# Local layers: 128-row transposes split into pairs of 64-row transposes, fixed PSUM banks, another order

## The chip, the cores and the metric

The kernel runs on one core of one Trainium2 chip. The metric is the device time of one execution in microseconds (us); a comparison takes the median of several executions. A profile of one execution tells what each engine did and when: TensorE (PE, with its weight loads shown apart as PEld), VectorE (DVE), ScalarE (ACT), GpSimd (POOL) and the DMA queues that SyncE (SP) feeds.

## What is computed

The program is a tower of layers over 2 x 1024 tokens, 256 wide. The change lies in its last part alone, six local transformer layers (`_L1_ffn_ref`), cut here to what matters:

```python
def local_attention(q, k, v):           # windows of 64 tokens
    ...                                 # bk2, bv2: the window before and the own one, 128 keys
    sim = jnp.einsum('bhwie,bhwje->bhwij', bq, bk2) * QK_SCALE
    sim = jnp.where(mask, -jnp.finfo(sim.dtype).max, sim)
    attn = jax.nn.softmax(sim, -1)
    out = jnp.einsum('bhwij,bhwje->bhwie', attn, bv2)
    ...
def attn_layer(x, Wqkv, qs, ksc, Wo):   # 16 heads of 64
    q, k, v = jnp.split(x @ Wqkv, 3, -1)
    q = l2norm(q) * qs
    k = l2norm(k) * ksc
    q = q * cos * scale + rotate_half(q) * sin * scale
    k = k * cos * inv + rotate_half(k) * sin * inv
    return local_attention(q, k, v).transpose(...) @ Wo
def ffn_layer(x, g, bln, W1, b1, W2, b2):
    xn = (x - mu) / jnp.sqrt(var + 1e-05) * g + bln
    a, gate = jnp.split(xn @ W1 + b1, 2, -1)
    return a * jax.nn.gelu(gate, approximate=False) @ W2 + b2
for i in range(DEPTH):                  # 6
    x = attn_layer(shift_tokens(x), Wqkv[i], q_scale[i], k_scale[i], Wo[i]) + x
    x = ffn_layer(shift_tokens(x), ln_g[i], ln_b[i], W1[i], b1[i], W2[i], b2[i]) + x
```

## The kernel before

`local_layers` cuts the tokens into 16 tiles of 128. Each engine runs the same loop: 6 layers of 16 steps, and six more steps to drain. In step t the engines work on several tiles at once: tile t (its transpose and the q projection), t-1 (k and v projections, rotary products), t-2 (queries and keys turned, scores, mask), t-3 (softmax, probabilities turned, product with the values, output projection), t-4 (residual, norm) and t-5 (the feed-forward part). Which job follows which on an engine is written out by hand in that engine's function `step`. An engine takes its jobs strictly in that order; a job waits on semaphores for its inputs and for the buffers that it overwrites. `raw`, `rot`, `swp` and `probs` exist once, so the tile behind must wait until the one ahead has let go of them.

What the change touches:

- **Turning.** TensorE turns a block by a product with the identity (`pe.transpose`); the block is the loaded weight, the identity is streamed. `transpose_q` (L2395) and `transpose_k` (L2405) each turn 8 blocks of 128x128 per tile (two heads wide, 128 tokens), in two halves of 4; `transpose_p` (L2435) turns 16 (one head each), in four quarters q = 0 to 3. That is 32 per step.
- **Takers.** DVE copies the turned queries out of PSUM (`take_q`, L2748), ACT the keys (`take_k`, L2612), both share the probabilities (`take_p`, L2774 on DVE, L2604 on ACT).
- **Neighbours on TensorE.** `scores` (L2426) works on 64x64 tiles of the array, four side by side; `weigh` (L2454) on 128x64 tiles, two side by side; all others on the whole array: `project` (L2385), `ffn_in` (L2489, L2493), `ffn_out` (L2504), `project_out` (L2465), `transpose_x` (L2371), `transpose_xn` (L2474). In the program an ordinary fp32 product gives two records of the trace, a transpose one.
- **PSUM.** Banks 0 to 3 are a ring for 13 wide jobs a step (`W_JOBS`), banks 4 to 6 a ring for 12 turned ones (`T_JOBS`), bank 7 holds the two narrow ones. A job takes the ring's next bank, and `area_free` has it wait until the job that held that bank last has been taken out.
- **POOL** multiplies the rotated halves (`swapped`, L2294), raises norms to the power -1/2 (`invert_norms`, L2304, `invert_deviation`, L2324), makes the rotary table (`rotate_part`, L2286), divides the probabilities by their sums (`normalise_probs`, L2330), adds a bias (`add_bias`, L2311) and, in the last layer alone, adds the residual of the whole tower (`add_residual`, L2318), which waits for `finish` on DVE.

Of the kernel before, what the change touches and what calls it, by code (L numbers as in the profile page):

```python
# [12 lines left out]
P = 128  # L13
D = 256
# [4 lines left out]
QT = SEQ // P  # L19
# [1937 lines left out]
def local_layers(c, spilled, ahead):  # L1957

    nc, ins = c.nc, c.ins
    with ExitStack() as ctx:  # L1960
# [61 lines left out]
        qt_done, kt_done, qt_taken, kt_taken = some("qt_done"), some("kt_done"), some("qt_taken"), some("kt_taken")  # L2022
# [3 lines left out]
        p_done, p_taken = some("p_done", 4), some("p_taken", 4)  # L2026
# [7 lines left out]
        W_JOBS = [("k", 0, 1), ("f", 2, 5), ("k", 1, 1), ("f", 0, 5), ("f", 1, 5), ("s", 0, 2), ("s", 2, 2), ("s", 1, 2), ("s", 3, 2), ("v", 1, 1), ("q", 0, 0), ("q", 1, 0), ("v", 0, 1)]  # L2034
        T_JOBS = [("x", 0, 0), ("qt", 0, 2), ("p", 0, 3), ("qt", 1, 2), ("kt", 1, 2), ("kt", 0, 2), ("p", 3, 3), ("p", 1, 3), ("p", 2, 3), ("o", 0, 3), ("o", 1, 3), ("xn", 0, 4)]
        W_BANKS, T_BANKS = 4, 3
        NARROW_JOBS = [("w2", 0, 5), ("wo", 0, 3)]
# [11 lines left out]
        def area_free(pe, jobs, kind, index, n, banks=1):  # L2049

            at = [(k, x) for k, x, _ in jobs].index((kind, index))
            t, back = n + jobs[at][2], 0
            for _ in range(8 * len(jobs)):
                at -= banks
                while at < 0:
                    at, back = at + len(jobs), back + 1
                k, x, lag = jobs[at]
# [8 lines left out]
        def bank_of(jobs, banks, first, kind, index, j):  # L2066

            at = [(k, x) for k, x, _ in jobs].index((kind, index))
            return c.PS[:, first + (len(jobs) * (j + jobs[at][2]) + at) % banks, :]

        def wide(kind, index, j):
            return bank_of(W_JOBS, W_BANKS, 0, kind, index, j)

        def turned(kind, index, j):
            return bank_of(T_JOBS, T_BANKS, W_BANKS, kind, index, j)

        def score_bank(q, j):

            return wide("s", q, j).rearrange("p (i k) -> p i k", i=4)
# [25 lines left out]
        with nc.Block() as block:  # L2105
# [162 lines left out]
            def _(pool):  # L2268
# [64 lines left out]
                def step(t, i, l):  # L2333
                    t2, t3, t4, t5, t6 = (stage(t, i, l, lag) for lag in (2, 3, 4, 5, 6))
                    if t3:
                        invert_norms(t3)
                    if t3:
                        swapped(t3, 1, 1)
                    if t3:
                        swapped(t3, 1, 0)  # L2340
                    if t2:
                        rotate_part(t2)
                    if t4:
                        normalise_probs(t4, 0)
                    if t4:
                        normalise_probs(t4, 1)
                    if t4:
                        normalise_probs(t4, 3)
                    if t4:
                        normalise_probs(t4, 2)  # L2350
                    if t5:
                        add_bias(t5)
                    if t2:
                        swapped(t2, 0, 0)
                    if t5:
                        invert_deviation(t5)
                    if t2:
                        swapped(t2, 0, 1)
# [5 lines left out]
            def _(pe):  # L2364
                def transpose_x(tile):
                    n, j, ly = tile
                    area_free(pe, T_JOBS, "x", 0, n, T_BANKS)
                    bank = turned("x", 0, j)
# [5 lines left out]
                def project(tile, kind, half):  # L2374
                    n, j, ly = tile
                    w = "qkv".index(kind)
                    area_free(pe, W_JOBS, kind, half, n, W_BANKS)
# [4 lines left out]
                    for k in range(DC):  # L2382
                        at = (j % 4) * P + 1 - k
                        rhs = (wqk[:, w, k, half * CH:(half + 1) * CH] if w < 2 else wv[:, k, half * CH:(half + 1) * CH])
                        mm = pe.matmul(wide(kind, half, j), xT[:, k, at:at + P], rhs, start=(k == 0), stop=(k == DC - 1))  # L2385
# [639 lines left out]
```

## Time and profile before

| | us |
|---|---|
| median of 3 executions (4022.85 to 4025.42) | 4024.27 |
| span of the profiled execution | 4021.8 |
| TensorE busy in it | 3913.3 (97%) |
| DVE / ACT / POOL busy | 2987.0 / 2685.2 / 2150.0 |
| first and last `transpose_x` of the local layers | 1178.3 and 3904.9 |

TensorE's rows overlap, because products are pipelined: a row's duration reaches past the start of the next. The cost of a group of products is therefore read as the start of the next group less its own start. A copy out of PSUM, an addition or a multiplication on another engine is read by its duration.

### The profile page before, as it was taken

How to read it: one execution, taken by the hardware profiler on the slowest of the kernel's cores; microseconds unless marked ns; L12 is line 12 of the kernel's file. 1: busy time of each engine (PE TensorE's matmuls, PEld its weight loads, DVE VectorE, ACT ScalarE, POOL GpSimd, SP SyncE). 2: the span in 40 equal slices, each digit the busy share in tenths (PEclk: the TensorE clock that was granted, in tenths of full speed). 3: DMA queues.
4: the chain of work that ended last, by engine and by line, in shares of the span. 5: the costliest groups of instructions: out<-in, count | busy, mean ns of one | idle time of the engine just before them, and what ended most of it. 6: DMA issues, size and time to landing. Idle time of an engine off the chain costs nothing.

```text
span 4021.8 us, 95883 instructions
## 1 busy us (share of the span) xinstructions
PE 3913.3 (97%) x32396; PEld 2815.8 (70%) x32396; DVE 2987.0 (74%) x5305; ACT 2685.2 (67%) x7154; POOL 2150.0 (53%) x1351
## 2 busy tenths in 40 slices
PE   8999999999689999999999999999999999999998
PEld 4666546666346777777777777777777777777777
DVE  6888558886778777777777777777777777777775
ACT  3777537776647666677767667676766767666775
POOL 2000010000138777777777777777777777776764
PEclk8999989999799999999999999999999999999999
DMA  6111143220130001110012000120011100111110
GB/s 165 44 47 42 21 126 78 56 52 21 63 124 22 19 23 44 39 43 19 23 53 55 22 18 21 53 54 19 22 45 39 44 18 22 52 55 26 24 25 22
DMA packets 103125, 177.24 MB, mean 44 GB/s; under 512 B 27140, under 2 KB 61728, under 8 KB 102560
## 3 DMA queue, kind: packets, MB, share of 16 engines
q1 hardware_dynamic: 101920, 169.54, 15.7%
q8 instruction: 247, 4.05, 0.4%
q0 software_dynamic: 768, 2.10, 0.3%
q14 instruction: 190, 1.56, 0.1%
HBM read 94.77 MB, written 23.07 MB: 29 GB/s over the span
## 4 chain that ended last, share of the span: by engine, by line
PE 69%; POOL 0%; DVE 0%; issue 0%; ACT 0%; POOLq 0%; ACTq 0%; DVEq 0%
PE PS L2385 24%; PE PS L2489 11%; PE PS L2465 8%; PE PS L2504 7%; PE PS L2454 5%; PE PS L2426 5%; PE PS L2435 4%; PE PS L2405 2%; PE PS L2395 2%; PE PS L2493 1%; PE PS L2474 1%; PE PS L2371 1%; POOL rinv L2304 0%; DVE rot L2740 0%; POOL swp L2294 0%
## 5 line engine op out<-in xcount | busy, mean ns | idle before, releaser
L2385 PE MATMUL PS<-B,xT 128*128 128x512 f32 x2304 | 1055.2, 594 | 1.5 <-POOL hidden L2275 1.5
L2330 POOL TENSOR_TENSOR probs<-probs,prob_recip 128x512 f32<-128x512 f32 x384 | 569.1, 1484 | 394.3 <-DVE prob_recip L2769 394.3
L1014 DVE TENSOR_REDUCE maxima<-PS 128x1 f32<-128x512 f32 x1024 | 632.3, 680 | 110.9 <-PE PS L848 110.5
L2385 PEld LDWEIGHTS PS<-B,xT 128*128 128x128 f32 x2304 | 424.0, 191 | 384.0 <-issue 373.7
L978 ACT ACTIVATE probs<-PS 128x512 f32<-128x512 f32 x1024 | 520.2, 602 | 155.6 <-PE PS L862 155.0
L2294 POOL TENSOR_TENSOR swp<-raw,table 128x512 f32<-128x512 f32 x384 | 611.2, 1602 | 3.8 <-DVE ss L2711 3.7
L2640 ACT ACTIVATE probs<-probs,neg 128x128 f32<-128x128 f32 x1536 | 596.7, 401 | 7.1 <-DVE neg L2763 6.0
L2304 POOL TENSOR_TENSOR rinv<-ssm,power 128x32 f32<-128x32 f32 x96 | 524.5, 5463 | 3.1 <-DVE ssm L2718 2.3
L2489 PE MATMUL PS<-xnT,B 128*128 128x128 f32 x3840 | 475.4, 275 | 0.9 <-issue 0.9
L2489 PEld LDWEIGHTS PS<-xnT,B 128*128 128x128 f32 x3840 | 451.5, 192 | 2.2 <-issue 2.1
L848 PE MATMUL PS<-k_stack,q_stack 112*128 112x512 f32 (+1 forms) x1024 | 429.9, 441 | 8.0 <-PEq L715 5.2
L862 PE MATMUL PS<-q_stack,k_stack 128*128 128x512 f32 x1024 | 393.3, 415 | 2.1 <-ACT probs L978 2.1
L832 POOL COPY v_head<-B 128x256 f32 (+1 forms) x64 | 25.3, 404 | 685.9 <-PE PS L873 646.6
L2740 DVE TENSOR_TENSOR rot<-rot,rinv 128x1024 f32<-128x1024 f32 x192 | 334.2, 1740 | 30.1 <-POOL rinv L2304 30.1
L2465 PE MATMUL PS<-B,oT 128*128 128x256 f32 x1536 | 347.4, 379 | 0.6 <-DVE X L2836 0.6
L2465 PEld LDWEIGHTS PS<-B,oT 128*128 128x128 f32 x1536 | 291.6, 190 | 80.3 <-issue 44.5
L2754 DVE TENSOR_TENSOR probs<-PS,maskf 128x512 f32<-128x512 f32 x384 | 263.2, 686 | 110.2 <-PE PS L2454 110.0
L2748 DVE COPY qT<-PS 128x512 f32<-128x512 f32 x192 | 132.6, 691 | 275.1 <-PE PS L2395 275.0
L2631 ACT ACTIVATE oT<-PS 128x512 f32<-128x512 f32 x192 | 114.8, 598 | 298.3 <-PE PS L2454 298.3
L2588 ACT ACTIVATE raw<-PS 128x512 f32<-128x512 f32 x384 | 229.9, 599 | 124.6 <-PE PS L2385 111.8
L2640 ACT ACTIVATION_READ_ACCUMULATOR probs<-probs,neg 128x1 f32 x1536 | 307.2, 200 | 0.0
L2324 POOL TENSOR_TENSOR rstd<-vare,power 128x1 f32<-128x1 f32 x96 | 137.9, 1436 | 311.7 <-DVE vare L2808 311.7
(281 smaller groups left out, 7343.4 us busy)
## 6 DMA issues: line engine op xcount, KB each, us to landing
V_window<-V SPq DMA_DIRECT2D x180, 256.0 KB, 2.9
B<-in_L_ffn_Wqkv SPq DMA_DIRECT2D x18, 1024.0 KB, 5.6
B<-in_L_ffn_W SPq DMA_DIRECT2D x18, 640.0 KB, 4.7
q_stack<-spin_qk SPq DMA_DIRECT2D x128, 80.0 KB
k_stack<-spin_qk SPq DMA_DIRECT2D x128, 80.0 KB
tok_qk<-H SPq DMA_DIRECT2D x32, 256.0 KB
q_stack<-tok_qk SPq DMA_DIRECT2D x128, 64.0 KB, 2.7
k_stack<-tok_qk SPq DMA_DIRECT2D x128, 64.0 KB, 2.7
```

What stands on the lines that cost most here:

```text
L848: pe.matmul(SM(r, k), qs[0:KMAX, r, q * P:(q + 1) * P], ks[0:KMAX, r, half * CH:(half + 1) * CH], start=True, stop=True).then_inc(sm_done, 1)
L862: pe.matmul(ST(r, k), ks[:, r, (k // 2) * P:(k // 2 + 1) * P], qs[:, r, (k % 2) * CH:(k % 2 + 1) * CH], start=True, stop=True).then_inc(st ...
L978: act.activation(probs[:, k // 2, (k % 2) * CH:(k % 2 + 1) * CH], ST(r, k), ACT.Exp).then_inc(exp_done, 1)
L1014: dve.tensor_reduce(maxima[:, k // 2, k % 2:k % 2 + 1], SM(r, k), AX.X, ALU.max).then_inc(sm_maxed, 1)
L2294: pool.tensor_tensor(swp[:, w, :, a:a + LD // 2], raw[:, w, :, b:b + LD // 2], table[:, j % 2, 2 + w, a:a + LD // 2].rearrange("p (o d) -> ...
L2304: pool.tensor_tensor(rinv[:, :], ssm[:, :], power[:, :], ALU.pow).then_inc(S["inv_ready"], 1)
L2330: pool.tensor_tensor(view, view, psr[:, 4 * q:4 * q + 4].rearrange("p (h o) -> p h o", o=1) .to_broadcast([P, 4, P]), ALU.mult).then_inc(p ...
L2385: mm = pe.matmul(wide(kind, half, j), xT[:, k, at:at + P], rhs, start=(k == 0), stop=(k == DC - 1))
L2465: mm = pe.matmul(ATT, oT[:, j % 2, k * P:(k + 1) * P], wo[:, k, :], start=(k == 0), stop=(k == PAIRS - 1))
L2489: mm = pe.matmul(bank[:, at * P:(at + 1) * P], w1[:, w, k, f * P:(f + 1) * P], xnT[:, k, :], start=(k == 0), stop=(k == DC - 1), skip_grou ...
L2640: ins_ = act.activation(probs[:, h, :], src, ACT.Exp, bias=neg[:, h:h + 1], accum_out=psum_[:, h:h + 1])
L2740: dve.tensor_tensor(rot[:, w, :, :], rot[:, w, :, :], rinv[:, w * LH:(w + 1) * LH].rearrange("p (h o) -> p h o", o=1).to_broadcast([P, LH, ...
```

## The change

Queries, keys and probabilities are turned in pairs: rows 0 to 63 of a block in one transpose, rows 64 to 127 in another, each on its own 64-row half of the array and into its own PSUM bank (`tile_size` [64, 128]). Each turned half is 64 columns wide. There are 64 such transposes a step in place of 32, in 4 jobs in place of 8; a job now turns all 8 pairs of heads of q or of k, or 8 heads of probabilities, and fills two banks, one for each 64-token half v. The takers copy one bank each, for one v and all heads of it: as many copies of as many elements as before, written in pieces of 64. Each of the 25 wide and turned jobs of a step has a PSUM bank of its own choice out of 0 to 6, written in a table. The `step` of TensorE, ACT, DVE and POOL is in another order; SP's is unchanged.

```diff
-        W_JOBS = [("k", 0, 1), ("f", 2, 5), ("k", 1, 1), ("f", 0, 5), ("f", 1, 5), ("s", 0, 2), ("s", 2, 2), ("s", 1, 2), ("s", 3, 2), ("v", 1, 1), ("q", 0, 0), ("q", 1, 0), ("v", 0, 1)]
...
-        W_BANKS, T_BANKS = 4, 3
...
+        JOBS = [("k", 1, 1, 5), ("k", 0, 1, 6), ("f", 2, 5, 3), ("qt", 0, 2, 5), ("qt", 1, 2, 1), ("f", 0, 5, 0), ("x", 0, 0, 5), ("f", 1, 5, 4), ("p", 0, 3, 5), ("p", 1, 3, 1), ("kt", 0, 2, 3), ("kt", 1, 2, 6), ("p", 2, 3, 0), ("p", 3, 3, 2), ("o", 0, 3, 5), ("o", 1, 3, 0), ("s", 0, 2, 6), ("s", 1, 2, 1), ("s", 2, 2, 5), ("s", 3, 2, 3), ("q", 1, 0, 3), ("q", 0, 0, 6), ("v", 1, 1, 0), ("v", 0, 1, 1), ("xn", 0, 4, 6)]
...
-        def bank_of(jobs, banks, first, kind, index, j):
...
-            return c.PS[:, first + (len(jobs) * (j + jobs[at][2]) + at) % banks, :]
...
+        def bank_of(kind, index):
+
+            return c.PS[:, [b for k, x, _, b in JOBS if (k, x) == (kind, index)][0], :]
...
-                def transpose_q(tile, half):
-                    n, j, ly = tile
-                    area_free(pe, T_JOBS, "qt", half, n, T_BANKS)
-                    bank = turned("qt", half, j)
+                def transpose_q(tile):
+
+                    n, j, ly = tile
+                    for v in range(2):
+                        area_free(pe, JOBS, "qt", v, n)
                     pe.wait_ge(rotated[0], n + 1)
-                    for i in range(4):
-                        pair = 4 * half + i
-                        mm = pe.transpose(bank[:, i * P:(i + 1) * P], rot[:, 0, 2 * pair:2 * pair + 2, :].rearrange("p h d -> p (h d)"), c.ident[:, :])
-                    mm.then_inc(qt_done[half], 1)
...
+                    pe.sem_inc(S["pe_settled"], 1)
+                    for pair in range(PAIRS):
+                        for v in range(2):
+                            rows = slice(v * WINDOW, (v + 1) * WINDOW)
+                            mm = pe.transpose(bank_of("qt", v)[:, pair * WINDOW:(pair + 1) * WINDOW],
+                                              rot[rows, 0, 2 * pair:2 * pair + 2, :].rearrange("p h d -> p (h d)"), c.ident[rows, rows])
+                    mm.then_inc(qt_done, 1)
...
+                def transpose_p(tile, u):
+
+                    n, j, ly = tile
+                    for v in range(2):
+                        area_free(pe, JOBS, "p", 2 * u + v, n)
+                    for w in range(2):
+                        pe.wait_ge(probs_ready[2 * u + w], n + 1)
+                    pe.sem_inc(S["pe_settled"], 1)
+                    for i in range(8):
+                        for v in range(2):
+                            rows = slice(v * WINDOW, (v + 1) * WINDOW)
+                            mm = pe.transpose(bank_of("p", 2 * u + v)[:, i * WINDOW:(i + 1) * WINDOW], probs[rows, 8 * u + i, :], c.ident[rows, rows])
+                    mm.then_inc(p_done[u], 1)
...
+                def take_p(tile, u, v):
+                    n, j, ly = tile
+                    dve.wait_ge(p_done[u], n + 1)
+                    dve.tensor_copy(probs[:, 8 * u:8 * u + 8, v * WINDOW:(v + 1) * WINDOW],
+                                    bank_of("p", 2 * u + v).rearrange("p (i t) -> p i t", i=8)).then_inc(p_taken[2 * u + v], 1)
...
```

`transpose_k` and `take_k` change as `transpose_q` does, `take_q` as `take_p`. The order is seen in the built programs. First TensorE, in a step in the middle of the layers, from the last projections of one step up to the scores, before:

```order
L2371 MATMUL PS<-ident,X 128x128 x2
L2489 MATMUL PS<-xnT,B 128x128 x4
L2493 MATMUL PS<-xnT,w_tail 106x128 x2
L2395 MATMUL PS<-ident,rot 128x128 x4
L2385 MATMUL PS<-B,xT 128x512 x2
L2435 MATMUL PS<-ident,probs 128x128 x4
L2489 MATMUL PS<-xnT,B 128x128 x8
L2395 MATMUL PS<-ident,rot 128x128 x4
L2405 MATMUL PS<-ident,rot 128x128 x8
L2489 MATMUL PS<-xnT,B 128x128 x8
L2435 MATMUL PS<-ident,probs 128x128 x12
L2426 MATMUL PS<-kT,qT 64x128 x32
```

The same stretch of TensorE after the change, up to the first products with the values (L2378 is `project`, L2496 and L2500 `ffn_in`, L2391, L2405 and L2442 the turning of q, k and probabilities, L2364 `transpose_x`, L2461 `weigh`):

```order
L2378 MATMUL PS<-B,xT 128x512 x4
L2496 MATMUL PS<-xnT,B 128x128 x4
L2500 MATMUL PS<-xnT,w_tail 106x128 x2
L2391 MATMUL PS<-ident,rot 128x64 x16
L2496 MATMUL PS<-xnT,B 128x128 x8
L2364 MATMUL PS<-ident,X 128x128 x2
L2496 MATMUL PS<-xnT,B 128x128 x8
L2442 MATMUL PS<-ident,probs 128x64 x16
L2405 MATMUL PS<-ident,rot 128x64 x16
L2442 MATMUL PS<-ident,probs 128x64 x16
L2461 MATMUL PS<-probs,V_window 64x64 x2
```

The turned jobs now stand as one run of q alone and one run of p, k, p, and `weigh` comes straight behind the second p, ahead of the scores; both k projections stand ahead of `ffn_in`, and `transpose_x` behind the turning of q.

Second POOL, one step of the last layer, before:

```order
L2318 TENSOR_TENSOR H_back<-H_back,X 128x256
L2304 TENSOR_TENSOR rinv<-ssm,power 128x32
L2294 TENSOR_TENSOR swp<-raw,table 128x16x32 x2
L2286 TENSOR_TENSOR table<-base,s_350 128x256
L2330 TENSOR_TENSOR probs<-probs,prob_recip 128x512 x4
L2311 TENSOR_TENSOR AB<-A,b_348 128x256
L2294 TENSOR_TENSOR swp<-raw,table 128x16x32
L2324 TENSOR_TENSOR rstd<-vare,power 128x1
L2294 TENSOR_TENSOR swp<-raw,table 128x16x32
```

And after (L2311 is `add_residual`, L2297 `invert_norms`, L2279 `rotate_part`, L2287 `swapped`, L2323 `normalise_probs`, L2304 `add_bias`, L2317 `invert_deviation`):

```order
L2311 TENSOR_TENSOR H_back<-H_back,X 128x256
L2297 TENSOR_TENSOR rinv<-ssm,power 128x32
L2279 TENSOR_TENSOR table<-base,s_350 128x256
L2287 TENSOR_TENSOR swp<-raw,table 128x16x32
L2323 TENSOR_TENSOR probs<-probs,prob_recip 128x512
L2287 TENSOR_TENSOR swp<-raw,table 128x16x32
L2323 TENSOR_TENSOR probs<-probs,prob_recip 128x512
L2304 TENSOR_TENSOR AB<-A,b_348 128x256
L2287 TENSOR_TENSOR swp<-raw,table 128x16x32 x2
L2323 TENSOR_TENSOR probs<-probs,prob_recip 128x512 x2
L2317 TENSOR_TENSOR rstd<-vare,power 128x1
```

The four divisions of probabilities, which stood together ahead of `add_bias` and two `swapped`, are now spread, and the last two of them stand behind those; the table stands ahead of `swapped`.

## Rows read from the trace of the kernel before

**Rows 1.** The page: shares of the chain that ended last, by engine

```profile
PE 69%; POOL 0%; DVE 0%; issue 0%; ACT 0%; POOLq 0%; ACTq 0%; DVEq 0%
```

**Rows 2.** Busy time by stretch: start:end, length, PE, PEld, DVE, ACT, POOL, PEclk, DMA

```profile
1400.00:1800.00 400.00, 399.89 (x3462) 301.97 (x3461) 297.15 (x514) 278.96 (x823) 292.86 (x164) 1.00 0.14 37
```

**Rows 3.** Timeline of TensorE over one step: start, duration, engine, line, operation, count

```profile
1999.85 0.38 PE L2371 MATMUL PS<-ident,X 128*128 128x128 f32 x2
...
2001.40 0.60 PE L2395 MATMUL PS<-ident,rot 128*128 128x128 f32 x4
2001.83 1.88 PE L2385 MATMUL PS<-B,xT 128*128 128x512 f32 x4
...
2006.21 1.04 PE L2405 MATMUL PS<-ident,rot 128*128 128x128 f32 x8
2007.09 1.95 PE L2489 MATMUL PS<-xnT,B 128*128 128x128 f32 x16
2008.87 1.47 PE L2435 MATMUL PS<-ident,probs 128*128 128x128 f32 x12
2010.28 1.98 PE L2426 MATMUL PS<-kT,qT 64*64 64x128 f32 x64
2012.18 0.34 PE L2454 MATMUL PS<-probs,V_window 128*64 128x64 f32 x4
2012.35 0.29 PE L2454 MATMUL PS<-probs,V 128*64 128x64 f32 x4
...
2013.98 0.29 PE L2454 MATMUL PS<-probs,V 128*64 128x64 f32 x4
2014.20 2.86 PE L2504 MATMUL PS<-B,hidden 128*128 128x256 f32 x12
2016.89 3.60 PE L2385 MATMUL PS<-B,xT 128*128 128x512 f32 x8
...
2029.15 0.38 PE L2371 MATMUL PS<-ident,X 128*128 128x128 f32 x2
```

**Rows 4.** `transpose_x` by line (first and last start), and the sixth one's start

```profile
L2371 PE MATMUL PS<-ident,X x192: 272/273/445, 1178.3 to 3904.9; 128*128 128x128 f32 x192
...
1266.88 0.38 PE L2371 MATMUL PS<-ident,X 128*128 128x128 f32 x2
```

**Rows 5.** Start of the scores: weight loads and products in the first 0.02 us

```profile
2010.27 0.15 PEld L2426 LDWEIGHTS PS<-kT,qT 64*64 64x64 f32 x4 [0.17 <-issue]
2010.28 0.34 PE L2426 MATMUL PS<-kT,qT 64*64 64x128 f32 x4
```

**Rows 6.** Weight loads by line and shape, local layers: busy us, mean ns

```profile
L2385 PEld LDWEIGHTS PS<-B,xT 128*128 128x128 f32 x2304 | 424.0, 191 | 384.0 <-issue 373.7 <-ACT swp L2589 0.3 <-DVE probs L2754 0.2
...
L2435 PEld LDWEIGHTS PS<-ident,probs 128*128 128x128 f32 x1536 | 176.2, 141 | 53.1 <-issue 51.3 <-DVE qT L2748 0.9
...
L2454 PEld LDWEIGHTS PS<-probs,V 128*64 128x64 f32 x3072 | 156.2, 138 | 0.0
```

**Rows 7.** DVE's copy of turned probabilities out of PSUM, 2000 to 2450 us

```profile
L2774 DVE COPY probs<-PS 128x512 f32<-128x512 f32 x32 | 22.0, 687 | 4.3 <-PE PS L2435 4.3
```

**Rows 8.** POOL by line and shape, 2000 to 2450 us: busy us, mean ns

```profile
L2294 POOL TENSOR_TENSOR swp<-raw,table 128x512 f32<-128x512 f32 x61 | 97.1, 1602 | 0.0
L2330 POOL TENSOR_TENSOR probs<-probs,prob_recip 128x512 f32<-128x512 f32 x63 | 94.0, 1492 | 74.1 <-DVE prob_recip L2769 74.1
L2304 POOL TENSOR_TENSOR rinv<-ssm,power 128x32 f32<-128x32 f32 x15 | 81.5, 5435 | 0.3 <-issue 0.3
L2286 POOL TENSOR_TENSOR table<-base,s 128x256 f32<-128x256 f32 x15 | 25.7, 1712 | 0.0
L2324 POOL TENSOR_TENSOR rstd<-vare,power 128x1 f32<-128x1 f32 x15 | 21.9, 1463 | 48.7 <-DVE vare L2808 48.7
L2311 POOL TENSOR_TENSOR AB<-A,b 128x256 f32<-128x256 f32 x16 | 11.7, 731 | 0.0
```

**Rows 9.** Timeline of POOL: two divisions of probabilities, one step

```profile
2002.89 1.93 POOL L2330 TENSOR_TENSOR probs<-probs,prob_recip 128x512 f32<-128x512 f32 x1 [2.63 <-DVE prob_recip L2769]
2005.05 1.04 POOL L2330 TENSOR_TENSOR probs<-probs,prob_recip 128x512 f32<-128x512 f32 x1 [0.22 <-DVE prob_recip L2769]
```

More of the change, by code:

```diff
@@ L2047, in local_layers, with area_free @@
         LAST_LAG = 6
-        def area_free(pe, jobs, kind, index, n, banks=1):
-            at = [(k, x) for k, x, _ in jobs].index((kind, index))
-            t, back = n + jobs[at][2], 0
+        def area_free(pe, jobs, kind, index, n):
+            at = [(k, x) for k, x, _, _ in jobs].index((kind, index))
+            bank, t, back = jobs[at][3], n + jobs[at][2], 0
             for _ in range(8 * len(jobs)):
-                at -= banks
-                while at < 0:
+                at -= 1
+                if at < 0:
                     at, back = at + len(jobs), back + 1
-                k, x, lag = jobs[at]
+                k, x, lag, other = jobs[at]
+                if other != bank:
+                    continue
                 before = t - back - lag
@@ L2399, in transpose_k @@
+                    mm.then_inc(qt_done, 1)
+                def transpose_k(tile):
                     n, j, ly = tile
-                    area_free(pe, T_JOBS, "kt", half, n, T_BANKS)
-                    bank = turned("kt", half, j)
+                    for v in range(2):
+                        area_free(pe, JOBS, "kt", v, n)
                     pe.wait_ge(rotated[1], n + 1)
-                    for i in range(4):
-                        pair = 4 * half + i
-                        mm = pe.transpose(bank[:, i * P:(i + 1) * P], rot[:, 1, 2 * pair:2 * pair + 2, :].rearrange("p h d -> p (h d)"), c.ident[:, :])
@@ L2406, in transpose_k @@
-                    mm.then_inc(kt_done[half], 1)
+                    pe.sem_inc(S["pe_settled"], 1)
+                    for pair in range(PAIRS):
+                        for v in range(2):
+                            rows = slice(v * WINDOW, (v + 1) * WINDOW)
+                            mm = pe.transpose(bank_of("kt", v)[:, pair * WINDOW:(pair + 1) * WINDOW],
+                                              rot[rows, 1, 2 * pair:2 * pair + 2, :].rearrange("p h d -> p (h d)"), c.ident[rows, rows])
@@ L2723, in cosines @@
                     dve.wait_ge(S[("raw_q", "raw_k")[w]], 2 * n + 2)
-                    for h in range(2):
-                        wait(dve, (qt_done, kt_done)[w][h], n)
+                    wait(dve, (qt_done, kt_done)[w], n)
                     dve.tensor_tensor(rot[:, w, :, :], raw[:, w, :, :],
@@ L2884, in step @@
                     if t4:
[L2885 to L2893 removed]
+                        aggregate(t4)
+                    if t4:
+                        variance(t4)
                     if t2:
```

290 lines of the change are left out of this document (136 added, 154 removed).

## Prediction

> **What bounds the kernel now.** I read the chain that ended last first: TensorE holds 69% of it, and every other engine rounds to nothing [rows 1]; what is not shown of the chain lies ahead of the local layers, which the change doesn't touch. Then the busy time by stretch: in the middle of the local layers TensorE is busy for 399.89 of 400 us at a granted clock of 1.00, which is the 2.4 GHz level, while DVE has 297, POOL 293 and ACT 279 [rows 2]. So a step lasts as long as its products on TensorE, and the others have a quarter of it to spare. The reader should then go through one step on TensorE [rows 3]: group follows group without a gap. From the sixth `transpose_x` (1266.88) to the last, the 96th (3904.9), lie 90 steps [rows 4]: (3904.9 - 1266.9) / 90 = 29.31 us each. The first five steps, while the pipeline fills, take 1266.9 - 1178.3 = 88.6 us together.
>
> **What a step loses.** The turned groups of a step take, from start to next start [rows 3], 0.43 us for 4 transposes of q (2001.40 to 2001.83; the second four of q and the first four of p cost as much), 0.88 for 8 of k and 1.41 for 12 of p: 3.59 us. One transpose is 0.88 / 8 or 0.43 / 4, 0.109 us. In the 1.41 stand 12 x 0.109 = 1.31 and 0.10 of something else, on which below. So 32 x 0.109 = 3.49 us leave the step.
>
> **What it gains.** 64 transposes of half a block come. The trace has none of them; the nearest rows are `weigh` and `scores`. `weigh` has the same 64 streamed columns, on two tiles side by side: from 2012.35 to 2013.98 fourteen groups of 4 records start, 1.63 / 56 = 0.0291 us each [rows 3], 0.058 for a pair. `scores` streams 128 columns, on four tiles, and two of the four are the two row halves that the change uses. There, four loads and four products start within hundredths of a microsecond [rows 5]; at one transpose's 0.109 for 128 columns and four at a time a record costs 0.027. So row halves do work side by side, loads included, and weights are loaded behind running products. Bounds for a half transpose: 0.027 (scores) and 0.058 (halves strictly in turn, a pair's time of `weigh` for each). I take 0.030, close to `weigh`: its streamed width is the same, and the load that must hide behind the partner is about the same too. A load of 128 ordinary columns lasts 191 ns, one of 64 lasts 138 [rows 6]; 64 more columns cost 53 ns, so 85 of each load are fixed. A load for a transpose lasts 141, of which 56 remain for its 128 columns. A pair then needs 56 to 60 ns: 64 x 0.030 = 1.92 us.
>
> **Changes of the array's shape.** A stretch of products of another shape starts late. Ahead of the scores 0.10 us are lost (above). Scores take 1.90 us to the next group; 16 x 0.109 = 1.74, so 0.16 are lost around their end. `weigh` takes 2.02 [rows 3]; 64 x 0.0291 = 1.86, so 0.16 again. Before, there are three such changes a step (to scores, to `weigh`, back). After, there are six: to the halves for q, back for `ffn_in`, to the halves for p, k, p, then `weigh`, scores, back. Three more at 0.16 are 0.48 us; bounds 0.1 in all (as a half-row shape might cost nothing against its neighbours) and 0.9 (0.3 each, since two of them empty a queue of short products). The Trainium skill, TensorEngine Tiling (Array Packing), section Key Properties, says that a change of tiling mode, not of tile, drains the engine; these rows agree, with 0.10 to 0.16 us for each.
>
> **A new wait, and the takers.** `weigh` now stands behind the second p job. It needs both copies of the first: 0.27 us until the last transpose's row ends, 0.69 for the copy [rows 7], and two hand-offs of about 0.1 (an estimate from back-to-back rows): 1.16 us after that transpose starts. Meanwhile k and the second p give 32 x 0.030 = 0.96 and the change of shape 0.16, together 1.12. That is even, so a wait of 0 to 0.3 us; I take 0.1. Behind it only TensorE's own next jobs queue. The copies cost nothing: the same count and size, on DVE and ACT with a quarter of the step free [rows 2]; should writing in pieces of 64 cost more, this wait grows by as much. Fixed banks cost nothing where the taker is done in time; the closest is bank 5, where `transpose_x` follows q's first half: one `ffn_in` of 16 records (1.78 us) covers hand-off and copy.
>
> **New step:** 29.31 - 3.49 + 1.92 + 0.48 + 0.1 = 28.32 us, 0.99 less. 90 steps: 89 us.
>
> **POOL's chain.** It is second in length. `variance` on DVE releases `invert_deviation`; then POOL goes through its row up to the last division: 1.46 + 5.44 + 1.71 + 4 x 1.60 + 4 x 1.49 + 0.73 = 21.7 us [rows 8]; then the second p (0.48), a change (0.16), `weigh` (1.86), a change, the first half of scores (0.88), mask, aggregate and variance with hand-offs (about 1.4, an estimate): 26.7 us in a step of 28.3. It fits, with 1.6 to spare. In the last layer the ring is longer: `finish` behind `ffn_out` releases `add_residual`, then POOL needs 0.73 + 5.44 + 1.71 + 6.41 + 5.97 + 0.73 = 21.0, then p, `weigh`, all of scores and `ffn_out` with their changes 7.2, hand-offs and `finish` 0.8: 29.0, over 28.3. Before, the divisions stood 3.9 us earlier (bias and two `swapped` came behind), so that this ring had room. I charge 0.7 us for 11 steps: 8 us (0 to 20).
>
> **Ends.** In the filling steps TensorE waits for chains; there the table (1.71 us) stands ahead of `swapped`, and `transpose_x` behind a copy of q. About 2 us in each of five steps, 10 us (0 to 15; no gain, since both moves lengthen the chain). Three draining steps still hold transposes: 3 us saved.
>
> **Sum.** 4021.8 - 89 + 8 + 10 - 3 = 3948 for the profiled execution; the median of the runs lies 2.5 above its span: **3950 us**.
>
> **Rivals.**
>
> *Loads in turn (slower).* If the loads of the two row halves share one path, the 56 ns of a load are paid 64 times: 3.58 us, as much as the 32 old transposes, and the three changes stay on top. Step 29.31 - 3.49 + 3.58 + 0.48 = 29.88, 0.57 more; 90 x 0.57 + 15 at the ends: 4090. It decides from about 0.045 us a half transpose on. For it: each half carries a full 128 columns to load, so the change doubles the columns loaded, and no row has 128 columns in a half. Against it: rows 5.
>
> *Loads at the ordinary price (slower).* If a half block is loaded at the ordinary rate, 191 - 85 = 106 ns for 128 columns, and the halves' loads run two at once, a half transpose costs 0.053 us: 64 x 0.053 = 3.4, a step of 29.8, about 4080. Against it: the load of today's transpose, 141 ns [rows 6], is the same operation on twice the rows. A rule of the Trainium skill speaks for it: TensorE: Matmul & The Clock Gate, section LDWEIGHTS, has a load take its columns / 1.2 ns whatever its rows, 107 ns for 128 columns of 64 rows as of 128. For ordinary loads the trace agrees (106), for those of transposes it doesn't (56).
>
> *POOL takes over.* A division takes 1.04 us alone and 1.93 where DVE works in SBUF beside it [rows 9]. If the new order puts all four against such work, POOL's chain grows by 4 x 0.44 to 28.5, and with `swapped` stretched likewise to about 29: half a us more in 90 steps, and 1.8 in the last layer: 4000 to 4020, say 4005. It decides from 1.6 us of extra time on POOL on. Against it: its spans hold the mixture already.
>
> *Dearer changes.* At 0.3 us for each new change and 0.3 for the wait at `weigh`, the step is 0.6 longer: 4005.
>
> *Better.* Halves as cheap as scores, 0.027, and changes that cost 0.1 in all: step 27.7, 1.6 less: 3895.
>
> *Half transposes no cheaper than whole ones* (the pairs don't overlap at all and width saves nothing): 64 x 0.109, 3.5 us more a step, about 4370.
>
> **How the numbers follow.** Forecast 62%, with its own range of 3915 to 3985; loads in turn 10%; loads at the ordinary price 4%; POOL 8%; dearer changes 8%; better 5%; no cheaper at all 3%. The range of 3900 to 4010 takes in the forecast and most of the two that lie above it. About 0.2%, 8 us, is what a measurement here can tell from no change. Faster by more (under 4016): 0.62 + 0.05 + most of POOL and dearer changes, 0.80. Within: 0.05. Slower: 0.15, nearly all of it the two rivals on loads.
>
> **What would show it.** Right: 16 half transposes in 0.46 to 0.52 us from start to next start; weight loads of the two halves starting within 0.02 us of each other; TensorE busy all through the middle, a step of 28.2 to 28.4; the last 11 steps longer by up to 1.5 us, with `add_residual` ahead. Wrong: half transposes spaced 0.05 or more apart (loads); gaps of TensorE ahead of the second p with POOL as releaser; gaps of several tenths ahead of `weigh`, or 0.3 at each change of shape. A cost that I have not seen at all would show as a step of TensorE without gaps that is longer than this sum.

## Result, and the profile after

The changed kernel takes **4175.1 us** (4170.68 to 4178.65) beside 4023.82 for the kernel before: ratio **1.037**, 95% interval 1.036 to 1.0389. The forecast was 3950, and slower had a chance of 0.15. The span of the profiled execution is 4176.5 us, 228.5 more than the sum of 3948.

The starts of `transpose_x` (L2364 now) cut it into stretches. The last column is a kernel of the experiments, `e4_all_three`, which keeps the change and mends three places of it.

| us | before | forecast | after | mended |
|---|---|---|---|---|
| start to first `transpose_x` | 1178.3 | 1178.3 | 1179.3 | 1179.0 |
| five filling steps together | 88.6 | 98.6 | 112.2 | 106.5 |
| next 80 steps, each | 29.31 | 28.32 | 30.29 | 28.54 |
| last 10 steps, each | 29.31 | 29.0 | 33.48 | 28.34 |
| last `transpose_x` to the end | 117.1 | 114.8 | 126.7 | 111.2 |

Of the 228.5 us the 80 steps have 158, the last ten 45, the filling 14, the rest 12.

First the stretch that [rows 2] show for before:

```profile
1400.00:1800.00 400.00, 380.32 (x3821) 281.62 (x3820) 300.57 (x501) 271.65 (x791) 247.48 (x160) 0.99 0.14 37
```

The columns are those of [rows 2]. TensorE, busy for 399.89 of 400 us before, now stands still for 20. One step of it after the change, from the output projection to the last p job:

```profile
2002.19 3.62 PE L2472 MATMUL PS<-B,oT 128*128 128x256 f32 x16
...
2010.50 0.71 PE L2391 MATMUL PS<-ident,rot 64*128 64x64 f32 x16
2011.14 2.05 PE L2496 MATMUL PS<-xnT,B 128*128 128x128 f32 x16
2014.25 0.44 PE L2364 MATMUL PS<-ident,X 128*128 128x128 f32 x2 [1.05 <-DVE qT L2749]
2014.52 1.95 PE L2496 MATMUL PS<-xnT,B 128*128 128x128 f32 x16
2016.40 0.71 PE L2442 MATMUL PS<-ident,probs 64*128 64x64 f32 x16
2016.95 0.67 PE L2405 MATMUL PS<-ident,rot 64*128 64x64 f32 x16
2017.46 0.67 PE L2442 MATMUL PS<-ident,probs 64*128 64x64 f32 x16
```

The halves do nearly what was forecast: 16 of k in 2017.46 - 2016.95 = 0.51 us, 0.032 each. What was not forecast stands ahead of `transpose_x`: a wait for DVE's copy of q, which has to leave bank 5. DVE in the same step:

```profile
2005.85 0.42 DVE L2787 TENSOR_TENSOR A<-PS,X 128x256 f32<-128x256 f32 x1 [0.81 <-PE PS L2472]
2006.31 0.29 DVE L2797 BATCH_NORM_STATS2 stats<-A 128x6 f32<-128x128 f32 x1
2006.52 1.64 DVE L2734 TENSOR_TENSOR rot<-rot,swp 128x1024 f32<-128x1024 f32 x1
2008.08 0.23 DVE L2771 RECIPROCAL prob_recip<-prob_sums 128x4 f32<-128x4 f32 x2
2011.63 0.29 DVE L2797 BATCH_NORM_STATS2 stats<-A 128x6 f32<-128x128 f32 x1 [3.33 <-DMA A<-A]
2011.84 1.75 DVE L2740 TENSOR_TENSOR rot<-rot,rinv 128x1024 f32<-128x1024 f32 x1
2013.52 1.27 DVE L2749 COPY qT<-PS 128x512 f32<-128x512 f32 x2
```

Q is turned by 2011.14, but DVE sits in front of the second statistics, `moments(t4, 1)`, until 2011.63: it needs the rows of A that SP's DMA shifts by one token, which start from the residual addition (2005.85). The DMA is issued at 2006.37:

```profile
2006.37 0.65 SPq L2199 DMA_DIRECT2D A<-A  x1
```

The data is there 5.3 us after the addition ended (2011.6 less 2006.3). Before the change the statistics came 8.8 us after the addition's start; the new order on DVE has it come for them 2.5 us behind that start (2008.3). Over the whole kernel, from the page:

```profile
L2797 DVE BATCH_NORM_STATS2 stats<-A 128x6 f32<-128x128 f32 x192 | 56.5, 294 | 330.5 <-DMA A<-A 326.8
```

326.8 / 96 = 3.4 us of DVE's time in each step. In the last layer a second place breaks. POOL, then the way from POOL's second `swapped` over DVE and ACT, then TensorE:

```profile
3888.04 0.56 POOL L2317 TENSOR_TENSOR rstd<-vare,power 128x1 f32<-128x1 f32 x1 [8.68 <-DVE vare L2811]
3892.17 1.57 POOL L2311 TENSOR_TENSOR H_back<-H_back,X 128x256 f32<-128x256 f32 x1 [3.57 <-DVE X L2839]
3893.70 6.42 POOL L2297 TENSOR_TENSOR rinv<-ssm,power 128x32 f32<-128x32 f32 x1
...
3903.97 1.26 POOL L2287 TENSOR_TENSOR swp<-raw,table 128x512 f32<-128x512 f32 x1
```

```profile
3905.34 1.98 DVE L2734 TENSOR_TENSOR rot<-rot,swp 128x1024 f32<-128x1024 f32 x1 [1.00 <-POOL swp L2287]
...
3907.43 0.60 ACT L2587 ACTIVATE raw<-PS 128x512 f32<-128x512 f32 x1 [1.72 <-DVE rot L2734]
3907.93 0.59 ACT L2588 ACTIVATE swp<-PS 128x512 f32<-128x512 f32 x1
```

```profile
3905.26 0.60 PE L2500 MATMUL PS<-xnT,w_tail 128*106 128x128 f32 x4
3908.66 1.11 PE L2391 MATMUL PS<-ident,rot 64*128 64x64 f32 x16 [2.81 <-ACT swp L2588]
3909.70 3.78 PE L2496 MATMUL PS<-xnT,B 128*128 128x128 f32 x16
3913.28 0.64 PE L2364 MATMUL PS<-ident,X 128*128 128x128 f32 x2
```

POOL idles 3.57 us for `finish` and only then begins its long row. Its second `swapped` ends late, DVE's addition (L2734) waits for it, and ACT's copy of the next tile's first k projection, which overwrites `raw` and `swp`, waits for DVE. That projection lies in bank 5, and q's first half is turned into bank 5 next. So TensorE stands still for 2.81 us until ACT has emptied the bank, and afterwards takes 3913.28 - 3909.70 = 3.58 us for an `ffn_in` that takes 1.88 at 2.4 GHz (2014.52 to 2016.40): the granted clock from 3909 to 3913 us is 0.50, the 1.2 GHz level. From 2011 to 2018 us, with its gap of 1.05 us, it stayed at 1.00.

```profile
3909.00:3913.00 4.00, 4.00 (x30) 3.88 (x28) 3.70 (x6) 2.64 (x5) 4.00 (x4) 0.50 0.00 1
```

### The profile page after: what moved, and what is told of

Same layout as the page of the kernel before. It is cut to its first block and busy times, and to the rows that moved or that the text cites. A ratio compares the mean times of both kernels' runs of the same rounds, so it can differ in the third digit from the quotient of the medians.

```text
span 4176.5 us, 102074 instructions
## 1 busy us (share of the span) xinstructions
PE 3892.0 (93%) x35468; PEld 2754.7 (66%) x35468; DVE 3087.8 (74%) x5305; ACT 2694.2 (65%) x7130; POOL 1932.1 (46%) x1351
## 5 line engine op out<-in xcount | busy, mean ns | idle before, releaser
L2378 PE MATMUL PS<-B,xT 128*128 128x512 f32 x2304 | 1025.3, 595 | 7.5 <-DVE probs L2756 3.4
L2378 PEld LDWEIGHTS PS<-B,xT 128*128 128x128 f32 x2304 | 438.9, 191 | 482.8 <-issue 468.8
L2287 POOL TENSOR_TENSOR swp<-raw,table 128x512 f32<-128x512 f32 x384 | 652.8, 1710 | 4.6 <-DVE ss L2712 4.6
L2297 POOL TENSOR_TENSOR rinv<-ssm,power 128x32 f32<-128x32 f32 x96 | 535.7, 5581 | 12.6 <-issue 7.6
L2496 PEld LDWEIGHTS PS<-xnT,B 128*128 128x128 f32 x3840 | 486.2, 202 | 52.0 <-issue 45.2
L2496 PE MATMUL PS<-xnT,B 128*128 128x128 f32 x3840 | 512.4, 288 | 0.9 <-issue 0.9
L2317 POOL TENSOR_TENSOR rstd<-vare,power 128x1 f32<-128x1 f32 x96 | 53.4, 556 | 940.0 <-DVE vare L2811 940.0
L2323 POOL TENSOR_TENSOR probs<-probs,prob_recip 128x512 f32<-128x512 f32 x384 | 419.8, 1104 | 107.7 <-DVE prob_recip L2771 107.7
L2740 DVE TENSOR_TENSOR rot<-rot,rinv 128x1024 f32<-128x1024 f32 x192 | 319.0, 1662 | 52.7 <-POOL rinv L2297 52.5
L2797 DVE BATCH_NORM_STATS2 stats<-A 128x6 f32<-128x128 f32 x192 | 56.5, 294 | 330.5 <-DMA A<-A 326.8
L2734 DVE TENSOR_TENSOR rot<-rot,swp 128x1024 f32<-128x1024 f32 x192 | 279.3, 1455 | 14.5 <-POOL swp L2287 13.8
```

The source lines that it names most:

```text
L2287: pool.tensor_tensor(swp[:, w, :, a:a + LD // 2], raw[:, w, :, b:b + LD // 2], table[:, j % 2, 2 + w, a:a + LD // 2].rearrange("p (o d) -> ...
L2297: pool.tensor_tensor(rinv[:, :], ssm[:, :], power[:, :], ALU.pow).then_inc(S["inv_ready"], 1)
L2323: pool.tensor_tensor(view, view, psr[:, 4 * q:4 * q + 4].rearrange("p (h o) -> p h o", o=1) .to_broadcast([P, 4, P]), ALU.mult).then_inc(p ...
L2378: mm = pe.matmul(bank_of(kind, half), xT[:, k, at:at + P], rhs, start=(k == 0), stop=(k == DC - 1))
L2496: mm = pe.matmul(bank[:, at * P:(at + 1) * P], w1[:, w, k, f * P:(f + 1) * P], xnT[:, k, :], start=(k == 0), stop=(k == DC - 1), skip_grou ...
L2740: dve.tensor_tensor(rot[:, w, :, :], rot[:, w, :, :], rinv[:, w * LH:(w + 1) * LH].rearrange("p (h o) -> p h o", o=1).to_broadcast([P, LH, ...
```

## Experiments

The theory: DVE's wait for the shifted rows delays the copy of q, and bank 5 passes the delay on; in the last layer POOL's residual does the like by way of the copy of k. The rival: the halves or the new order themselves are dearer than their rows show.

**The second statistics later.** Only DVE's order changes.

```diff
-                    if t4:
-                        moments(t4, 1)
                     if t2:
                         normalise(t2, 1)
...
-                    if t4:
-                        moments_ready(t4)
...
+                    if t4:
+                        moments(t4, 1)
+                    if t4:
+                        moments_ready(t4)
                     if t5:
                         gate(t5, 0)
```

> Part of the new order undone: the second half of the norm's moments, which waits for the shifted copy of A to land, moves on DVE from ahead of the q turning's copies to behind the copies of p. Theory (DVE stands still for the DMA, and with it TensorE's x transpose): DVE's wait for A in this place falls from 3.3 us a step to about 0, the x transpose no longer waits, steps 10 to 80 fall from 30.3 us to 28.3 to 28.6, and the whole to about 4010 (the last layer's long steps stay in part). Rival (the bank that x shares with q's first half is what costs, whatever DVE waits for): the x transpose still waits about 1 us a step, whole above 4120.

Measured: 4037.33 us, ratio 1.004 (1.0025 to 1.0054): 138 us gone. The commonest step is now 28.30 us. The time lies 27 us above the 4010 expected; the last ten steps stay at 33.41.

**`transpose_x` into another bank.** `("x", 0, 0, 5)` becomes `("x", 0, 0, 2)`; the order stays.

> One number of the bank table changed: the x transpose uses bank 2 and not bank 5, so that it no longer waits for the copy of q's first half. DVE's wait for the DMA stays. Theory (the wait for the DMA reaches TensorE only through this bank): DVE still waits about 3 us a step, TensorE's gap ahead of the x transpose closes, the ordinary step falls from 29.6 to about 28.5, steps at a layer's start stay longer because the DMA takes longer there; whole about 4060. Rival (DVE itself has become the bound): step and whole as they are, above 4150, the gap on TensorE moved elsewhere.

Measured: 4094.68, ratio 1.0175 (1.0158 to 1.0192), 80 us gone. DVE still waits 325.4 us in all for the DMA, but less of it reaches TensorE (commonest step 28.91). The time lies 35 us above the 4060 expected, as bank 5 is not the only way: `weigh` now waits for DVE's copies of p, 72 times and 48.1 us in all between 1300 and 3800 us.

**The residual in a gap.** POOL adds the tower's residual one step later, ahead of `invert_deviation`, where it idles; the stores and the end of the loops follow by a step.

```diff
-                    if t5:
-                        invert_deviation(t5)
-                    if t6 and ends(t6):
-                        add_residual(t6)
+                    if t7 and ends(t7):
+                        add_residual(t7)
+                    if t5:
+                        invert_deviation(t5)
```

> The last layer's addition of the tower's residual on POOL moves by one step, to the place where POOL waits anyway, ahead of the norm's deviation; the stores follow it. Theory (in the last layer the ring through POOL sets the pace): steps 86 to 95 fall from 33.5 us to about those of the other layers, 30.3; whole 4175 - 10 x 3.2 - 5 = about 4140. Rival (those steps are long for the DMA's sake or TensorE's clock): they stay above 32.5 and the whole above 4165.

Measured: 4132.52, ratio 1.028 (1.0263 to 1.0297), 43 us gone; the last ten steps take 29.79 in place of 33.48, the 80 before them 30.20.

**All three.**

> All three edits together. Theory: TensorE is busy all through again, every step 28.3 to 28.5 us, whole about 3955, under the kernel before by about 70 us, as the prediction's sum of TensorE's work has it. Rival (something else that I have not seen holds the steps, of which the DMA's wait is only the last symptom): steps above 29 and the whole above 4000.

Measured: **3967.09** (3965.35 to 3969.69), ratio **0.9863** (0.9846 to 0.9879), 56 us faster than before. In the stretch of [rows 2]:

```profile
1400.00:1800.00 400.00, 399.08 (x4106) 298.31 (x4104) 331.15 (x534) 289.03 (x839) 273.84 (x169) 1.00 0.15 38
```

**Two of the three,** with `transpose_x` in bank 5 again:

> The changed kernel with the later statistics and the residual addition moved on POOL, but with transpose_x in bank 5 as the change has it. The bank edit alone gave 80 us (4175 to 4095). If bank 5 is only where DVE's wait for the DMA reaches TensorE, the bank is worth nothing once that wait is gone: a floor of 28.30 us a step and a time within 15 us of the 3967 with all three edits. If sharing bank 5 costs by itself, 20 us or more of the 80 come back: 3987 us or more.

Measured: 3978.17, ratio 0.9887 (0.9871 to 0.9904). The bank, worth 80 us alone, is worth 11 when nothing delays its taker. The savings don't add up (138 + 80 + 43 = 261, all three 208) since two of them take away the same wait.

**Whole blocks in the mended order.** The loops go back to 32 whole transposes, here for p; the copies follow.

```diff
-                        for v in range(2):
-                            rows = slice(v * WINDOW, (v + 1) * WINDOW)
-                            mm = pe.transpose(bank_of("p", 2 * u + v)[:, i * WINDOW:(i + 1) * WINDOW], probs[rows, 8 * u + i, :], c.ident[rows, rows])
+                        mm = pe.transpose(bank_of("p", 2 * u + i // 4)[:, i % 4 * P:(i % 4 + 1) * P], probs[:, 8 * u + i, :], c.ident[:, :])
```

> The kernel with all three edits (3967 us, 28.30 us a step at its floor), with queries, keys and probabilities turned as whole 128-row blocks again: 32 transposes a step in place of 64 halves; order, banks and waits stay. If the halves are worth what the sum says, a step grows by 3.49 - 1.92 - 0.48 = 1.09 us to a floor of 29.39, and the time to 3967 + 90 x 1.09 = about 4065 us (4045 to 4080). If the new order and the banks bring the gain and the halves nothing, the floor stays at 28.3 and the time within 10 us of 3967.

Measured: 4050.71, ratio 1.0063 (1.0046 to 1.008). The commonest step is 29.30, so the halves are worth 1.00 us a step and 84 us in all. That is 14 us below the 4065 expected: the step's floor grew by 1.00 and not by 1.09 us, and the pauses described further down are rarer here (3.6 us in all against 12). The new order without the halves is slower than the old one: its commonest step is the same 29.30, and the five filling steps take 110.7.

**Is it the wait or the place?** The statistics stay in their place, but read the tile's own rows. The kernel leaves the shifted rows out of them; the wait for the DMA moves to `standardise`, later in the step.

```diff
-                    if part:
-                        dve.wait_ge(own_shift[j % 2], 16 * up_to(j, ly))
...
-                    dve.bn_stats(stats[:, 6 * part:6 * part + 6], A[:, after_first(j), 2 * part, :]).then_inc(S["bn_done"], 1)
+                    dve.bn_stats(stats[:, 6 * part:6 * part + 6], A[:, after_first(j), part, :]).then_inc(S["bn_done"], 1)
...
+                    dve.wait_ge(own_shift[j % 2], 16 * up_to(j, ly))
...
```

> The changed kernel with its order untouched, but the second statistics on DVE read the tile's own rows of A (the part that the residual addition has just written) and not the rows that the DMA brings; the wait for that DMA goes to standardise, about 15 us later. So the result isn't the reference's. If the landing of that DMA is what holds DVE, and through q's copy TensorE, the floor of a step falls from 29.55 to 28.3 us and the time to about 4037 us (4025 to 4055), as where the statistics were moved. If the place of the statistics in DVE's row is what costs (their work, or the order of the copies behind them), it stays near 4175.

Measured: 4034.66, ratio 1.0022 (1.0007 to 1.0036), commonest step 28.30. With the place unchanged the loss is gone: it is the landing.

**The same wait in the kernel before.** One line moves, `moments(t4, 1)` to ahead of `take_q(t2, 0)`.

> The kernel before, with one edit: the second statistics on DVE move up to stand ahead of q's first copy, about 3.3 us behind the residual addition, as in the changed kernel. DVE then waits some 2 us more for the DMA in every step (in rows of before the landing is about 5.3 us behind the addition). If a wait on DVE costs only where TensorE wants the delayed copy's bank soon, it costs little here, where the bank of that copy is wanted 3 groups (over 5 us) later: 4015 to 4050 us. If it costs wherever it stands, it costs what it does in the changed kernel, 1.25 us a step: about 4140 us.

Measured: 4065.04, ratio 1.0102 (1.0085 to 1.0118), above what the theory allowed and far below the rival. DVE waits here too:

```profile
2010.02 0.29 DVE L2794 BATCH_NORM_STATS2 stats<-A 128x6 f32<-128x128 f32 x1 [2.67 <-DMA A<-A]
2010.23 0.67 DVE L2748 COPY qT<-PS 128x512 f32<-128x512 f32 x1
...
1626.10 0.29 DVE L2794 BATCH_NORM_STATS2 stats<-A 128x6 f32<-128x128 f32 x1 [8.07 <-DMA A<-A]
```

In the step of the first line TensorE loses nothing; nearly all steps stay at 29.30. The reason is not a long cover: before, DVE stood still at the same place, for TensorE's turning of q:

```profile
2031.34 0.69 DVE L2748 COPY qT<-PS 128x512 f32<-128x512 f32 x1 [2.67 <-PE PS L2395]
```

The copy began 0.64 us behind the start of q's turning then (2030.70) and begins 0.85 behind it now (2009.38): the wait for the DMA falls into time in which DVE idled anyway. Of the 41 us, 33 lie in the steps at the five changes of layer, where the landing takes longer (the line at 1626.10), and 8 behind the last `transpose_x`. Of TensorE, after that long wait:

```profile
1628.32 1.94 PE L2405 MATMUL PS<-ident,rot 128*128 128x128 f32 x8 [3.28 <-DVE rot L2740]
```

What it waits for here is no bank but the keys that it is to turn: DVE's last product on them (L2740) stands behind the statistics. So a wait on DVE costs nothing where DVE would have idled, and more as soon as it outlasts that. How late a copy may come when its bank is wanted some 5 us later, as expected here, this run doesn't show.

**Why the landing takes so long.** The order of the changed kernel, the shift cut in two:

```diff
-                    sp.dma_start(A[1:P, after_first(j), 2, :], A[0:P - 1, after_first(j), 1, :]).then_inc(own_shift[j % 2], 16)
+                    sp.dma_start(A[1:P - 15, after_first(j), 2, :], A[0:P - 16, after_first(j), 1, :]).then_inc(own_shift[j % 2], 16)
+                    sp.dma_start(A[P - 15:P, after_first(j), 2, :], A[P - 16:P - 1, after_first(j), 1, :]).then_inc(own_shift[j % 2], 16)
...
-                        dve.wait_ge(own_shift[j % 2], 16 * up_to(j, ly))
+                        dve.wait_ge(own_shift[j % 2], 32 * up_to(j, ly))
```

> The changed kernel with its order untouched, but the shift of A goes out as two transfers, of 112 rows and of 15, in place of one of 127. In the trace of the changed kernel the 127 packets of 512 B follow each other, 0.026 us each, and take 3.3 of the 5.3 us from the residual addition to the end of DVE's wait. The Trainium skill (DMA: Bandwidth & Descriptors, Why a DMA increments its semaphore by 16 and not by 1) has a copy of 127 partitions go to one DMA engine, of 112 to 16, of 15 to 15. If the packets run side by side when the rows divide, they end some 1.5 us after the first issue, the data lands 2.5 to 3 us behind the addition, and DVE, which comes for it after 3.35 us, waits no more: a floor of 28.3 us a step and about 4037 us (4025 to 4060), as where the statistics were moved. If the packets stay in a row or the fixed part of a transfer is what lasts, the wait stays over 1.5 us and the time over 4130 us.

Measured: 4045.89, ratio 1.0056 (1.0038 to 1.0074): 129 us gone by cutting one transfer in two. The DMA issues between 1300 and 3600 us (count, KB, median us to landing), and DVE's wait in that stretch (us in all, times, longest):

```profile
A<-A SPq DMA_DIRECT2D x80, 56.0 KB, 1.9
A<-A SPq DMA_DIRECT2D x80, 7.5 KB, 2.0
```

```profile
DVE stats L2798 <- DMA A<-A: 80.8, 80, 4.7
```

The data is there 2.9 to 3.0 us after the addition ended (in the steps whose additions start at 1994.50 and 2023.28), not 5.3. The packets show why: the 127 of the changed kernel start one after the other from 2007.66 to 2010.88 us, those of the split transfers side by side from 1996.22 to 1997.22. A transfer of one row (0.5 KB), issued behind the shift, landed 4.7 us after its issue before the cut and 1.7 after it.

1.0 us of wait a step is left of 3.4, where the expectation had none: DVE comes for the rows 2.5 us behind the addition's start (2005.85 to 2008.3 above), sooner than the 3.35 us put there. 1.0 fits behind TensorE's work. The rule of the Trainium skill (DMA: Bandwidth & Descriptors, Why a DMA increments its semaphore by 16 and not by 1) that 127 partitions go to one DMA engine fits these rows. Only in the steps at a change of layer `transpose_x` still comes about 2 us late.

**The first steps.** Two attempts at what the filling has gained (106.5 us with all three edits, 88.6 before). First `transpose_x` ahead of `ffn_in` and of the turning of q:

> The kernel with all three edits, with transpose_x moved on TensorE from behind q's transposes and ffn_in to behind the second k projection, as in the kernel before. In the first steps, where TensorE waits for chains, the next tile's transposes then no longer wait for the turned q of the tile two behind. If that place costs most of the 18 us that the first five steps have gained (88.6 before, 106.5 with all three edits), they fall to about 95 us and the time to 3955 (3950 to 3962); a step in the middle stays at 28.3. If POOL's order (the table ahead of the swaps) costs them, the time stays within 4 us of 3967.

Measured: 3969.95, ratio 0.9864 (0.9847 to 0.988). The five steps fell to 101.9, but the steps and the drain behind them gave it back. Then POOL's table behind the swaps:

> The kernel with all three edits, with the table on POOL moved behind both swaps of k, and both swaps ahead of the first division, as before the change. If the table and the division between the swaps are what delays the rotated keys in the first five steps (106.5 us; 88.6 in the kernel before), these fall to some 100 us and the time to about 3960 us (3955 to 3963). If the first steps wait for other work, the time stays within 4 us of 3967; it rises if the first division now comes too late for the second p, in each step.

Measured: 3965.79, ratio 0.986 (0.9843 to 0.9876); the five steps take 105.7. Neither place holds most of the 18 us. With whole blocks in the same order the five steps took 110.7, so the order or the banks cost it and not the halves. Two things stand in the trace of `e4_all_three` and are not tested: in these steps TensorE waits 6.9 us, in 3 times, for ACT's copy of k out of bank 5, as in the last layer, and before the change it has no such wait; and the mean granted clock over the five steps is 0.88 against 0.93 before. The cause stays open.

**The pauses in the scores.** With all three edits a step takes 28.54 on average and 28.30 most often. Of these 19 us in 80 steps 12 lie in `scores`, in pauses that mostly have no releaser ("issue"):

```profile
2175.35 1.76 PE L2428 MATMUL PS<-kT,qT 64*64 64x128 f32 x56
2178.04 0.45 PE L2428 MATMUL PS<-kT,qT 64*64 64x128 f32 x8 [0.93 <-issue]
```

First theory, a bank: in the table of banks `("o", 0)` goes to bank 1, `("s", 1)` to 5, `("s", 2)` to 4.

> The kernel with all three edits, with three banks exchanged: the first product with the values goes from bank 5 to bank 1, and the scores of quarters 1 and 2 from banks 1 and 5 to 5 and 4, so that the second half of the scores no longer overwrites the bank that weigh filled just ahead of it and that ACT has to copy out in between (1 us of cover). In the middle of the layers the scores take 12 us more than 80 times their floor of 1.91 us, in some steps up to 1.2 us. If that bank causes it, a step in the middle falls from 28.54 to about 28.38 us and the time from 3967 to about 3955 us (3950 to 3960). If the scores wait there for the turned queries or keys, or for the mask of the tile before, nothing changes: within 4 us of 3967.

Measured: 3967.65, ratio 0.9859 (0.9843 to 0.9876). The scores still take 14 us more than 80 times 1.91, so these banks are not the cause. Then a stretch of long products in between:

```diff
                         weigh(t3, 1)
+                    if t5:
+                        ffn_in(t5, 1)
                     if t2:
                         scores(t2, 0)
```

> The kernel with all three edits, with the second part of ffn_in (16 products, 1.88 us) moved from ahead of the first p job to between weigh and scores. As it stands, three turned jobs, weigh and scores follow each other: 176 short products of about 0.03 us each, and in some steps the scores pause for up to 1.2 us without a wait that the profile shows. If the stream of instructions runs dry behind so many short ones, the longer products let it catch up: the 12 us that the scores take above their floor in the middle of the layers shrink to under 4, while one more change of shape adds 0.10 to 0.16 us to each of 90 steps: about 3967 (3958 to 3975). If the pauses have another cause (ACT late with keys or with the tile before), they stay, and the time rises to about 3980 (3975 to 3990).

Measured: 4060.83, ratio 1.0087 (1.007 to 1.0103). Both totals were far off, because the move made a new short hand-off (78 waits and 59 us between 1300 and 3800 us, of the 94 that the move cost):

```profile
1995.20 0.67 PE L2405 MATMUL PS<-ident,rot 64*128 64x64 f32 x16
1996.65 0.71 PE L2442 MATMUL PS<-ident,probs 64*128 64x64 f32 x16 [0.78 <-ACT hg L2652]
```

The second p job overwrites bank 0, which ACT's gelu of the first `ffn_in` part now leaves too late. The pauses in the scores did go: the scores took 1.91 us in every one of the 80 steps, while `ffn_in` ahead of them paused 2.1 us in all. That speaks for an instruction stream that runs dry behind some 170 short products in a row. It doesn't show it, since the scores also start later in the step and the new wait of 0.78 us stands ahead of them. Nor do the 16 KB transfers that the trace marks as instructions settle it: with all three edits one starts close to the scores in each of the 21 steps with a pause, but in 51 of the 59 others too.

## Why the prediction failed, step by step

- **What bounds it:** right for before. That nothing but TensorE's own work would set the new step was taken over from it, and fell.
- **Transposes, changes of shape, the wait at `weigh`:** right. 0.032 us for a half transpose (0.030 taken); three changes and the small wait within the sum. The step that the sum gave, 28.32, is the step that three experiments show at 28.30 once the wait is gone. That it agrees to 0.02 us is in part luck: 64 x 0.032 is 2.05 us, 0.13 over the term, so the changes and the wait must have come as much cheaper. The halves' worth measured alone is 1.00 us a step. Both rivals on loads fall: the first decided from 0.045 us a half transpose on and the second gave 0.053. A load of 64 rows lasts 141 ns, as that of 128 rows does [rows 6], and pairs run side by side.

```profile
L2442 PEld LDWEIGHTS PS<-ident,probs 64*128 64x128 f32 x2976 | 110.5, 141 | 12.9 <-issue 2.3
```

  The Trainium skill's rule (TensorE: Matmul & The Clock Gate, LDWEIGHTS) that rows don't matter for a load agrees with this pair of rows.
- **The failed step, "Fixed banks cost nothing where the taker is done in time; the closest is bank 5 ... one `ffn_in` of 16 records (1.78 us) covers hand-off and copy".** The bank was the right one to look at, and the cover was measured from TensorE's side alone. Whether DVE would be free to copy wasn't asked: the change puts `moments(t4, 1)` ahead of `normalise` and `take_q` on DVE, and that statistics job has a wait of its own, on a DMA. No term of the sum stood for it. Its price on TensorE was some 1.3 us in a common step and over 3 at a change of layer, 138 us in all.
- **"DVE and ACT with a quarter of the step free":** a share of busy time says that work fits, not that an engine is there at a given moment. DVE is busy for 300.57 of 400 us after and was for 297.15 before [rows 2].
- **Last layer, 0.7 us for 11 steps:** that `finish` and the residual ahead of POOL's row would set the pace was right; the way back to TensorE and the size were wrong, some 4.5 us more a step. The sum led the ring over the divisions to the turning of p. TensorE never waited there in the last layer: it waited in all ten steps (27.2 us) ahead of the turning of q, for ACT's copy of k out of bank 5, a neighbour on that bank that the prediction didn't look at. On the way the residual took 1.57 us and the norms 6.42, against 0.73 and 5.44 in the sum; and behind most of the gaps TensorE ran at 1.2 GHz, which the sum had no term for. Moving the residual gave 43 us back and took these waits away.
- **Filling, 10 us (0 to 15):** mis-sized; 23.6 were measured, 18 with all three edits. The two named causes were tried and don't hold most of it; what does stays open.
- **POOL takes over, dearer changes:** neither shows in the middle of the layers. In the common step no turned job waits for POOL.
- **A slip without effect:** the last rival's 4370 doesn't follow from its step. 64 x 0.109 in place of 64 x 0.030 is 5.06 us a step, 455 in 90 steps, about 4405.

## What to carry to other kernels

When a change moves a job, list what the job itself waits for, and ask how far the new place is behind the start of that; a DMA's landing belongs in the list as much as an engine's result. A fixed buffer with little cover turns any delay of its taker, whatever causes it, into a wait of the bound engine, so cover must be counted for the taker's whole queue, and for every neighbour on that buffer. And before moving work around a slow transfer, see whether its row count lets it be split.

## What the hardware showed unexpectedly

- A shift of 127 rows of 512 B inside SBUF held its reader until 5.3 us after the data was written; as 112 and 15 rows it did so until 2.9 to 3.0 us after, each part landing 1.9 to 2.0 us after its issue.
- After a gap of 2.81 us TensorE ran at half its clock for the next `ffn_in` (3.58 us for 1.88), which cost 1.7 us more than the gap's own length. Of the ten gaps of 2.15 to 2.89 us in the last layer nine had the granted clock at 0.50 in their course or within 1.4 us behind them; another of 2.81 us, ending at 3776.47, left it at 1.00, as did the gap of 1.05 us in the common step above.
- TensorE paused up to 1.2 us in a long row of products of 0.03 us each with no wait on record; the pauses went when longer products, and a wait of 0.78 us, stood ahead. Why is open.
